# First expert stage routed as 4 + 12 tiles, and the first two attention batches prepared among its routed pages

**Profile.** One profiled execution on the slowest core, in us unless ns is written; L12 is line 12 of the kernel. 1 busy time (PEld: TensorE's weight loads), 2 busy tenths in 40 slices (PEclk: granted clock), 3 DMA queues, 4 the chain that ended last, 5 costly groups with the idle time before them and its releaser, 6 DMA issues.

```text
span 341.6 us, 6539 instructions
## 1 busy us (share of the span) xinstructions
PE 289.6 (85%) x2124; PEld 182.4 (53%) x2146; DVE 231.3 (68%) x634; ACT 198.9 (58%) x441; POOL 161.9 (47%) x295
## 2 busy tenths in 40 slices
PE   0799989999346779999999999998999798999950
PEld 0756656666123444555656555555475376666640
DVE  6765733334558689898989898997976676343332
ACT  1236234455043679898998989897866531444520
POOL 2407788766455354352525364542120676165560
PEclk9999999999656599999999999999999999999995
DMA  6993155111400000000000000000000013511135
GB/s 189 188 329 117 54 135 94 47 56 47 139 0 2 0 1 3 3 0 2 2 1 2 0 3 2 2 1 3 2 0 3 23 48 93 148 40 38 47 109 185
DMA packets 21584, 18.41 MB, mean 54 GB/s; under 512 B 5072, under 2 KB 19152, under 8 KB 21296
## 3 DMA queue, kind: packets, MB, share of 16 engines
q1 hardware_dynamic: 19056, 12.87, 15.0%
q0 software_dynamic: 2496, 5.13, 4.7%
HBM read 10.29 MB, written 7.71 MB: 53 GB/s over the span
## 4 chain that ended last, share of the span: by engine, by line
PE 57%; DVE 24%; issue 5%; ACT 5%; POOL 5%; DMA 3%; SPq 1%; another core or an unknown queue 0%; POOLq 0%; ACTq 0%; DVEq 0%
PE bank L940 46%; DVE negmax L807 11%; PE bank L1108 4%; PE bank L1070 3%; DVE qT L800 3%; DVE xn L620 2%; PE bank L1056 1%; DVE rs L824 1%; DMA x<-in_x 1%; PE bank L949 1%; DVE stats L630 1%; ACT kT L549 1%; ACT probs L542 1%; DMA y_by_token<-ys,xg 1%; POOL y_by_token L336 1%
## 5 line engine op out<-in xcount | busy, mean ns | idle before, releaser
L807 DVE TENSOR_REDUCE negmax<-bank 128x2 f32<-128x512 f32 x128 | 83.8, 682 | 8.4 <-PE bank L940 6.3
L542 ACT ACTIVATE probs<-bank 128x512 f32<-128x512 f32 x128 | 72.1, 603 | 17.2 <-PE bank L940 16.7
L336 POOL DMA_INDIRECT y_by_token<-ys,xg x46 | 44.6, 971 | 31.2 <-issue 21.5
L940 PE MATMUL bank<-qT,kT 128*128 128x256 bf16 x256 | 49.4, 276 | 1.0 <-ACT probs L542 0.2
L773 DVE TENSOR_TENSOR rh<-rsg,bank 128x256 f32<-128x256 f32 x46 | 19.4, 421 | 45.1 <-ACT rsg L520 45.1
L327 POOL DMA_INDIRECT xs_sorted<-xs,slot x32 | 32.0, 999 | 35.9 <-ACT xs L473 15.6
L940 PE MATMUL bank<-rgu,xgT 128*128 x92 | 47.2, 596 | 0.7 <-ACT xgT L512 0.7
L940 PE MATMUL bank<-kT,qT 128*128 128x512 bf16 x106 | 41.7, 397 | 4.5 <-DVE negmax L807 2.4
L520 ACT ACTIVATE rsg<-bank 128x256 f32<-128x256 f32 x46 | 17.6, 383 | 36.9 <-PE bank L940 36.9
L1108 PE MATMUL bank<-tabb,parts 128*128 128x128 bf16 x384 | 31.6, 231 | 6.5 <-POOL parts L369 3.0
L549 ACT COPY kT<-bank 64x1024 bf16<-64x1024 bf16 x32 | 32.1, 1003 | 6.8 <-PE bank L1108 6.1
(11 more groups left out here) (114 smaller groups left out, 492.7 us busy)
## 6 DMA issues: line engine op xcount, KB each, us to landing
rgu<-in_rgu SPq DMA_DIRECT2D x1, 2048.0 KB, 19.8
xg<-xs_sorted SPq DMA_DIRECT2D x6, 258.0 KB, 4.5
xs_sorted<-xg SPq DMA_DIRECT2D x1, 1483.5 KB, 15.7
xg<-xs_sorted SPq DMA_DIRECT2D x6, 193.5 KB, 3.4
x<-in_x SPq DMA_DIRECT2D x4, 256.0 KB, 4.9
rdn<-in_rdn SPq DMA_DIRECT2D x1, 1024.0 KB, 16.5
xs<-y_by_token SPq DMA_DIRECT2D x8, 128.0 KB, 2.5
xs<-y_by_token SPq DMA_DIRECT2D x4, 256.0 KB, 4.0
```

The source lines that it names most:

```text
L336: g.indirect_dma_start(y_dram, bass.IndirectOffsetOnAxis(ap=xg[:, j, D:ROW].bitcast(U32), axis=0), ys[:, j, :], None, bounds_check=N + SLO ...
L542: a.activation(probs[:, h % 8, :], stbank[st_bank(i, h)][:], ACT.Exp, scale=float(DH) ** -0.5).then_inc(exp_done, 1)
L807: v_.tensor_reduce(negmax[:, w, t, h0 + 2 * pair:h0 + 2 * pair + 2], sbank[k % 2][:].rearrange("p (a s) -> p a s", a=2), AX.X, ALU.max, ne ...
L940: return t_.matmul(o_, l, r, start=start, stop=stop, **k)
```

**Starting point.**

| what | before |
| --- | --- |
| median time | 344.42 us |
| profiled execution, its own time | 343.39 us |
| its span | 341.6 us |
| PE busy | 289.6 us (85%) |
| DVE busy | 231.3 us (68%) |
| ACT busy | 198.9 us (58%) |
| POOL busy | 161.9 us (47%) |
| PE's share of the chain that ended last | 57% |

**Reference program.**

```python
x = x + 0.5 * ffn(layernorm(x))       # first expert stage
x = x + attn(layernorm(x))            # 8 batches, 16 heads of 8
x = x + 0.5 * ffn(layernorm(x))       # second expert stage, same weights

def ffn(x):                           # 2048 rows, F=256, E=8
    shared = swiglu(x, shared_gate, shared_up, shared_down)
    logits = x @ gate_w.T
    top = argmax(logits); score = sigmoid(max(logits))
    routed = swiglu(x * score, r_gate[top], r_up[top], r_down[top])
    return shared + routed

def attn(x):
    q, k, v = x @ W_q.T, x @ W_k.T, x @ W_v.T
    q, k = rope(q), rope(k)
    w = softmax(q k^T / sqrt(8))      # 256 x 256 for each batch and head
    return (w v) @ W_o.T
```

**Change tried.** The first expert stage finds places for 4 tiles and then for 12, where it was 12 and then 4; the second keeps 12 and 4. With 4 tiles in the first step their rows can lie only in the first 11 pages (4 + 7), so tiles 0 to 3 (batches 0 and 1) are loaded back once the results of 11 pages are scattered; the other tiles wait for all 23. All page loads of the first stage now wait for all 16 scatters. Among the last routed pages stand pieces of attention turns -3 and -2: adding the expert rows and moments of batches 0 and 1 (pages 15, 16), their normalising (18, 19), batch 0's transposes and projection, and half of its rotation. To free two PSUM banks for that, the buffers hT and ry of the routed pages have one bank each where they had two, in both stages. Attention begins at turn -2, which does only what is left; turn -1 projects batch 1 at its start and does several of its steps earlier. The memsets of kT, vx and parts on GpSimd move ahead of the scatters.

The diff, cut to its core:

```diff
-FIRST = 12
-STEP = (slice(0, FIRST), slice(FIRST, TILES))
+FIRST = (4, 12)
+STEP = [(slice(0, f), slice(f, TILES)) for f in FIRST]
 BEFORE_RSTD = 3
 HELD = 4
-SURE = FIRST - (E - 1)
+SURE = FIRST[1] - (E - 1)
 LOADS = [(0, 2), (2, SURE), (SURE, 8), (8, 12), (12, 16), (16, 20), (20, SLOT_TILES)]
-HOME = FIRST + E - 1
-PIECES = [(0, 2), (2, 4), (4, 8), (8, FIRST), (FIRST, 14), (14, TILES)]
+HOME = [f + E - 1 for f in FIRST]
+PIECES = [(0, 2), (2, 4), (4, 8), (8, 12), (12, 14), (14, TILES)]
...
-        gT_bank, gu_bank, hT_bank, ry_bank = bank[4:6], bank[6:8], (bank[3], bank[0]), bank[1:3]
-        logits_of = (bank[3][:, 0:FIRST * E], bank[0][:, 0:(TILES - FIRST) * E])
+        gT_bank, gu_bank, hT_bank, ry_bank = bank[4:6], bank[6:8], bank[3], bank[2]
...
-            for i in range(-3, B + 1):
+            for i in range(-2, B + 1):
...
-                        sp.wait_ge(scattered[0], 16 * FIRST * (n + 1))
-                    if j0 == SURE:
-                        sp.wait_ge(scattered[1], 16 * (TILES - FIRST) * (n + 1))
+                        sp.wait_ge(scattered[0], 16 * sum(FIRST[:n + 1]))
+                    if j0 == (0, SURE)[n]:
+                        sp.wait_ge(scattered[1], 16 * sum(TILES - f for f in FIRST[:n + 1]))
...
-                        sp.wait_ge(y_scattered[0], 16 * HOME * (n + 1))
-                    if i0 == FIRST:
-                        sp.wait_ge(y_scattered[1], 16 * (SLOT_TILES - HOME) * (n + 1))
+                        sp.wait_ge(y_scattered[0], 16 * sum(HOME[:n + 1]))
+                    if i0 == FIRST[n]:
+                        sp.wait_ge(y_scattered[1], 16 * sum(SLOT_TILES - h for h in HOME[:n + 1]))
...
# GpSimd
+            for u in range(2):
+                g.memset(kT[u][:].bitcast(F32), 0.0).then_inc(consts_set, 1)
             for c in range(CHUNKS):
                 ffn_rstd(0, c)
-
-            scatter(0, 0, range(FIRST))
-            scatter(0, 1, range(FIRST, TILES))
             for u in range(2):
-                g.memset(kT[u][:].bitcast(F32), 0.0).then_inc(consts_set, 1)
                 g.memset(vx[u][:], 0.0).then_inc(consts_set, 1)
                 g.memset(parts[u][:].bitcast(F32), 0.0).then_inc(consts_set, 1)
+            scatter(0, 0, range(FIRST[0]))
+            scatter(0, 1, range(FIRST[0], TILES))
...
+            def beside_routed(j):
+
+                if j == 14:
+                    turn(Turn(-3), "deviation")
+                if j == 15:
+                    turn(Turn(-2), "deviation")
+                if j == 21:
+                    turn(Turn(-2), 0)
+                if j == 22:
+                    turn(Turn(-2), 1)
+
+            scatter_results(0)
...
# VectorE: order of the first expert stage
-                    for c in range(1, CHUNKS):
-                        moments(n, c)
-                        normalise_chunk(n, c - 1)
-                    normalise_chunk(n, CHUNKS - 1)
+                    moments(n, 1)
+                    normalise_chunk(n, 0)
+                    moments(n, 2)
+                    normalise_chunk(n, 1)
+                    moments(n, 3)
                     choose(n, 0)
+                    normalise_chunk(n, 2)
                     weigh(n, 0)
+                    normalise_chunk(n, 3)
                     place(n, 0)
-                    shared_hidden(0)
                     choose(n, 1)
                     weigh(n, 1)
+                    place(n, 1)
+                    shared_hidden(0)
                     shared_hidden(1)
                     shared_add(0)
-                    place(n, 1)
...
# VectorE: pieces, and turns -2 and -1
+                if piece == "rows":
+                    add_experts(0, i + 3)
+                    moments_of(3, v)
+                    return
+                if piece == "normalise":
+                    normalise_batch()
+                    return
+                if piece == "turned":
+                    copy_turned()
+                    return
+                if piece == "rotate":
+                    rope(0)
+                    return
+                if i == -2:
+                    rope(1)
+                    copy_turned()
+                    return
+                if i == -1:
+                    rope(0)
+                    rope(1)
...
+            def beside_routed(j):
+
+                if j == 15:
+                    turn(Turn(-3), "rows")
+                if j == 16:
+                    turn(Turn(-2), "rows")
+                if j == 18:
+                    turn(Turn(-3), "normalise")
+                if j == 19:
+                    turn(Turn(-2), "normalise")
+                if j == 20:
+                    turn(Turn(-3), "turned")
+                if j == 22:
+                    turn(Turn(-2), "rotate")
...
# TensorE: order of the first expert stage
                     turn_chunk(n, 0)
+                    logits(n, 0)
                     turn_chunk(n, 1)
-                    logits(n, 0)
+                    logits(n, 1)
+                    count(n, 0)
                     turn_chunk(n, 2)
-                    logits(n, 1)
+                    turn_chunk(n, 3)
                     logits(n, 2)
+                    logits(n, 3)
                     pe.wait_ge(shw_loaded, 32)
                     shared_gate(n, 0, [0])
-                    count(n, 0)
+                    count(n, 1)
                     shared_gate(n, 0, [1])
                     shared_up(n, 0)
-                    turn_chunk(n, 3)
-                    logits(n, 3)
                     shared_gate(n, 1)
                     shared_up(n, 1)
                     shared_down(n, 0)
-                    count(n, 1)
                     shared_gate(n, 2)
...
# TensorE: routed pages
+                        if r + j >= 1:
+                            pe.wait_ge(hT_copied, r + j)
                         for k in range(2):
-                            ins = t_.transpose(hT_bank[u][:, k * P:(k + 1) * P], rh[:, u, k * P:(k + 1) * P], ident)
+                            ins = t_.transpose(hT_bank[:, k * P:(k + 1) * P], rh[:, u, k * P:(k + 1) * P], ident)
                         ins.then_inc(hT_filled, 1)
                     if has(-1):
                         v = 1 - u
                         pe.wait_ge(hT_copied, r + j)
-                        if r + j >= 3:
-                            pe.wait_ge(ys_ready, r + j - 2)
+                        if r + j >= 2:
+                            pe.wait_ge(ys_ready, r + j - 1)
                         for k in range(2):
-                            ins = mm(ry_bank[v][:, 0:D], rhT[:, v, k, :], rdn[:, bass.ds(experts[j - 1] * (2 * D) + k * D, D)], start=(k == 0), stop=(k == 1))
+                            ins = mm(ry_bank[:, 0:D], rhT[:, v, k, :], rdn[:, bass.ds(experts[j - 1] * (2 * D) + k * D, D)], start=(k == 0), stop=(k == 1))
                         ins.then_inc(ry_filled, 1)
+                    if n == 0 and j == 19:
+                        pe.wait_ge(sy_added, CHUNKS)
+                        attention_turn(Turn(-3), "rows")
+                    if n == 0 and j == 21:
+                        pe.wait_ge(aw_loaded, 32)
+                        attention_turn(Turn(-2), "project")
...
# TensorE: turns -2 and -1
+                if i == -2:
+                    turn_normalised()
+                    return
+                if i == -1:
+                    project(0)
+                    project(1)
...
-                    if n == (11 if i == -1 else 7) and T.m:
+                    if n == (5 if i == -1 else 7) and T.m:
                         turn_parts("qb")
-                    if n == (11 if i == -1 else 8) and T.m:
+                    if n == (5 if i == -1 else 8) and T.m:
                         turn_parts("kb")
```

More of the change, by code:

```diff
@@ L162, in build, with logits_of @@
         gate_bank, up_bank, down_bank, rank_bank = bank[4:6], bank[6:8], bank[1], bank[2]
-        gT_bank, gu_bank, hT_bank, ry_bank = bank[4:6], bank[6:8], (bank[3], bank[0]), bank[1:3]
-        logits_of = (bank[3][:, 0:FIRST * E], bank[0][:, 0:(TILES - FIRST) * E])
+        gT_bank, gu_bank, hT_bank, ry_bank = bank[4:6], bank[6:8], bank[3], bank[2]
+        logits_bank = ((bank[3], bank[7]), (bank[3], bank[0]))
         rank = rank_bank[:, 0:(TILES + 1) * E]
+        def logits_of(n, b):
+            s = STEP[n][b]
+            return logits_bank[n][b][:, 0:(s.stop - s.start) * E]
         def turned_bank(n, c):
@@ L322, in scatter @@
                 pool.wait_ge(slots_cleared, 16 * (n + 1))
-                first, last = STEP[b].start, STEP[b].stop
+                first = STEP[n][b].start
+                done = sum(STEP[m][b].stop - STEP[m][b].start for m in range(n))
                 for i in tiles:
-                    pool.wait_ge(xs_ready[b], n * (last - first) + i - first + 1)
+                    pool.wait_ge(xs_ready[b], done + i - first + 1)
                     g.indirect_dma_start(
@@ L354, in _, with turn @@
```

(133 more changed lines are left out.)

13 lines of the change are left out of this document (5 added, 8 removed).

**Outcome.** Faster: a run takes 0.58% less time than it did.

The changed kernel takes 342.14 us (median of 18 runs, 340.68 to 345.24), where the kernel before, on the same chip, takes 344.43 (18 runs, 342.69 to 345.34). The ratio is 0.9942, with a 95% interval of 0.9923 to 0.9961: 2.3 us faster, outside the forecast range of 330.5 to 340.0 and a quarter of the forecast gain.

The account below looks back on a forecast made before the run. PE has no gap among the routed pages; behind them batch 0's serial chain leaves it busy 4.75 of 10 us at clock 0.50. Gains 7.7 + 3 - 1 = 9.7 us give 334.7 us, range 330.5 to 340.0.

Parts of the forecast that it names:

- the start should hold: Program start to first page: no real change expected; before, slots of the first 12 tiles to first page took 21.1 us.
- a later start and for the single banks together: Deduction of 1 us from the gain, for a later start and single hT and ry banks.
- the shared expert would end near 46 us anyway: Ahead of the first page: shared expert ends near 46 us, despite two smaller placings before it.
- the slots of the last 12 tiles near 26 us: Ahead of the pages: these slots now gate the first page and come near 26 us, after two smaller placings.
- The pages, forecast to be 2.2 us longer: Routed pages: PE gains batch 0's projection, two halves of 0.91 us, and a transpose pair, about 0.4 us.
- VectorE has room: Among the routed pages: DVE, busy 3.90 of 10 us, has room for its pieces of the moved chain.
- The chain moved under the pages, forecast at 7.7 us: Batch 0's chain behind the pages: all but the last half rotation moves among them; last rotation over near 88.2, not 95.85.
- The work up to turn 0, forecast to be 3 us shorter: From 95.85 to 116.25 us: batch 1's rotations fill waits, its second half of heads is transposed earlier; 3 us gained.
- The strongest way to the other side: Late batch 0 and 1 rows stall pages, loads start 4 us later, clock 0.50 reaches turn 0: about 347; slower 0.07.

**Why the prediction missed the measured time.**

The forecast was 334.7 us, 9.7 us faster; measured were 342.14, 2.3 us faster (ratio 0.9942, 0.9923 to 0.9961).

**Main cause: the start of the pages.** The forecast said that the start should hold, and took off 1 us for a later start and for the single banks together. The first page began 5.93 us later, at 51.99 instead of 46.06 us. In the changed kernel GpSimd clears vx and parts from 14.28 to 19.61 us, and VectorE's cast of the one-hot, begun at 14.51 us, is held until 19.65; the normalising of two chunks, both placings and all 16 scatters stand behind it. With these four memsets put back behind the scatters, and nothing else changed, the cast took 0.18 us, the first page began at 48.07 us, and the kernel took 337.72 us, a ratio of 0.9847 to the 342.98 us of the kernel before on the same chip. So the memsets cost 3.9 us in the trace and 0.95% of the time, 3.3 us: of the 7.4 us that were missing about half, and the largest single term. With two of the four ahead, the cast took 2.68 us and ended 0.04 us behind the second. The step of the prediction that failed is "the start should hold": the sum has no term for the memsets, though the change moves them ahead of the scatters, and the prediction gives no reason for leaving them out. What was missing was a look at what GpSimd's work holds up on the engine next to it.

The Trainium skill has this, in "SBUF — State Buffer", section "Who interferes with whom": VectorE and GpSimd share one pair of SBUF ports under an exclusive lock, which `copy`, `cast` and `tensor_scalar` can need on VectorE's side, and while one engine has the pair "the other fully blocks". The traces agree: the held instructions are a cast (5.14 us instead of about 0.2) and a tensor_scalar (5.90 us for four instead of 1.12). They show one thing more: the cast did not get in between the memsets, it waited for the whole row of them, four or two.

**The rest of the late start, 2.0 us, is the order itself.** With the memsets behind, PE's first shared-expert matmul began at 21.92 us where it began at 18.19 before: the turning and the logits of chunk 3, which stood inside the shared expert before, now stand ahead of it. The forecast held that the shared expert would end near 46 us anyway, as it did before (46.03); its last matmuls ended at 47.57. The first load was issued at 45.71 us, since all loads now wait for the 16th scatter, and PE waited another 0.50 us for it. The forecast put the slots of the last 12 tiles near 26 us; they were written at 28.06.

**The pages, forecast to be 2.2 us longer, were 1.5 us longer** (40.85 instead of 39.35 us). That VectorE has room held: PE is busy 10.00 of 10 us with the pieces beside it. With the pieces moved behind the pages these took 40.04 us, so about 0.8 us is the pieces. The other 0.7 us are the single banks: the second expert stage has them and no pieces, and its pages took 40.00 us where they took 39.31 before. Of that, 0.58 us is seen at the last page, where PE waits for VectorE to empty the one ry bank.

**The chain moved under the pages, forecast at 7.7 us, was right in mechanism and near in size.** In the same kernel, with the pieces behind the last page instead of among the pages, the time rose from a ratio of 0.9847 to 1.0029, 6.3 us. Against the kernel before, the two stretches that the 7.7 us span gave 5.4 us: 6.91 less behind the last result, 1.50 more in the pages. The forecast let the last rotation end 0.7 us behind the last result; it ended 3.5 us behind. VectorE's half of it waits behind the last two result copies, and GpSimd puts a result scatter of 0.99 us ahead of it. Letting the rotation go ahead of that scatter moved the scatter ahead of the next step instead, and the time did not change measurably (338.17 us, ratio 0.9834, 0.9800 to 0.9868, against 0.9847 without that edit).

**The work up to turn 0, forecast to be 3 us shorter, was 1.5 us shorter** to the first transposed scores (18.92 instead of 20.40 us), and 0.9 us more by the first division. That the clock stays low for less here was not in the forecast: from the last rotation to the first transposed scores the mean granted clock was 0.69 (96.4 to 115.3 us), where it was 0.58 before (95.9 to 116.2 us). How much of the 2.4 us comes from the clock and how much from the order of the steps was not taken apart.

**The strongest way to the other side** named late rows of batches 0 and 1, loads 4 us later and a low clock reaching into turn 0, together 347 us. The late loads came, for another reason than was thought. The rows were there: they were loaded from 76.67 us and added at 80.03 without a wait. The low clock did not reach further into turn 0 than before: from 120 us on the granted clock was 1.00 in both.

**What to carry to other kernels.**

A move of "idle time" work on GpSimd has to be priced against VectorE: look for VectorE's casts and tensor_scalars from SBUF to SBUF in that stretch, and whether the path runs through them. The same row of four memsets cost 1.2 us in the old order and 3.3 in the new one, and beside the routed pages, where VectorE reads PSUM, memsets held none of the instructions shown below. When a gain is moved into a dense stage, check that stage's own start every time: here 3.9 us at the first page were 3.7 us of the span. And a step that is moved ahead in one engine's order helps only if the next step of the chain does not fall behind the same obstacle.

**What the runs showed of the hardware.**

VectorE's instructions that read PSUM were not held by memsets here. The kernel before clears parts on GpSimd from 49.13 to 50.96 us and kT from 50.88 us, beside the pages, and its timeline there reads:

```profile
49.13 1.83 POOL L348 MEMSET parts<- 128x2048 f32 x1
...
49.35 0.42 DVE L773 TENSOR_TENSOR rh<-rsg,bank 128x256 f32<-128x256 f32 x1 [0.55 <-ACT rsg L520]
...
50.88 1.83 POOL L346 MEMSET kT<- 128x2048 f32 x1
51.00 0.29 DVE L776 COPY ys<-bank 128x128 f32<-128x128 f32 x1
```

The product takes 0.42 us and the copy 0.29, and without a memset beside them, at 81.70 and 82.04 us, 0.42 and 0.28. One more kind was not held: in the changed kernel the tensor_tensor that makes the one-hot, from SBUF to SBUF, took 0.19 us at 14.29 us, beside the memset begun at 14.28, and it took 0.19 us with no memset there. The cast right behind it was the one held.

Two of the profiles show a lower clock behind a longer wait of PE ahead of the first page. In the kernel with half of the memsets ahead PE waited 1.46 us for the first load, the granted clock of the next stretch was 0.83 and fewer page matmuls got through (43 against 53 in the kernel with all of them behind, which waited 0.50 us and kept 1.00). Its pages took 42.44 us instead of 40.85. The windows of the two, the one with half first:

```profile
50.00:60.00 10.00, 10.00 (x43) 5.78 (x42) 2.80 (x9) 4.24 (x17) 2.10 (x3) 0.83 0.55 114
```

```profile
50.00:60.00 10.00, 10.00 (x53) 6.40 (x52) 4.09 (x12) 5.42 (x20) 4.04 (x6) 1.00 0.50 98
```

The kernel with batch 0's last rotation ahead of the last scatter showed the same in its profile (a wait of 1.65 us, then 0.83, and pages of 42.43 us). The kernels that waited 0.50, 0.55 and 0.98 us kept 1.00. Such a wait may so cost more than its own length; that it brings the clock down is what these five profiles suggest, and it was not tested apart.
